# Two graph layers with layer norms on 8 cores: list gathers moved behind the adjacency stream, the last product in float32, and pair keys by integer operations

### What does this kernel compute?

```python
def _L0_gnn_ref(inst_feature, aggregator_matrix, rel_pair_index, Wq, bq, Wk, bk):
    ...
    q = (inst_feature[sub] @ Wq.T + bq).reshape(-1, HEADS, DK)
    k = (inst_feature[obj] @ Wk.T + bk).reshape(-1, HEADS, DK)
    att = ((q * k).sum(-1) / np.sqrt(DK)).T
    scores = jnp.zeros((HEADS, n, n)).at[:, sub, obj].set(att)
    scores = jnp.where((1.0 - aggregator_matrix).astype(bool)[None], -jnp.inf, scores)
    scores = scores.at[:, di, di].set(1e-07)
    attn = jax.nn.softmax(scores, axis=2)
    return (attn.sum(axis=0) / HEADS) @ inst_feature

def _L1_gnn_ref(x, Coefficient2, A):      # called with Coefficient2 = A = adj
    adj = adjacent_mat((A + A.T) * 0.5)   # D^-1/2 (adj + I) D^-1/2
    return (Coefficient2 @ adj) @ x

x = _layernorm(x + _L0_gnn_ref(x, adj, pairs, Wq, bq, Wk, bk))
x = _layernorm(x + _L1_gnn_ref(x, adj, adj))
```

### What was edited?

- The sync engine issues all 16 adj tiles first, then x and own_t. Pairs, roll and diag are loaded from ScalarE's queue.
- The first two list gathers (S0) wait for eight cast tiles. The second two (S1) wait for all tiles and go into the stage buffers instead of the two list buffers; the gathers of x come behind them. The weights, which share the stage buffers, wait for the sums of S1.
- The list sums move behind the matches, and so do edge_maps and the first add_rows; the matches are not interrupted by them. The lists of remaining neighbours are made in two batches of eight tiles instead of five.
- The pair keys are computed by VectorE in integers instead of by GpSimd in float32.
- w and u stay in float32: no split on GpSimd, one ScalarE copy instead of two, and one float32 product for three float16 ones in `own_y`; the correction (`du`, `dx`) and the gather of its weights (`row_hot` with w) are float32 too.
- Twelve of the sixteen list matrices move from VectorE to ScalarE.

The core of the diff:

```diff
...
-        w16 = sb("w16", [P, 2, NT, OWN], F16)
+        w_all = sb("w_all", [P, NT, OWN], F32)
...
-        BATCHES = ((0, 2), (2, 6), (6, 10), (10, 14), (14, 16))
...
+        BATCHES = ((0, 8), (8, 16))
...
-        SUM_AT = {12: S0, 13: S0 + 1}
...
-            for J in range(OT):
+            for J in range(NT):
                 load_tile(J)
-            sp.wait_ge(cleared, 1)
-            for part in (0, 32):
-                sp.dma_start(pair_i[part:part + QP], pairs.rearrange("(q n) c -> q n c", q=QP)).then_inc(pairs_in, 16)
-            sp.dma_start(roll_t[:], roll).then_inc(roll_in, 16)
-            sp.dma_start(diag_t[:], diag).then_inc(diag_in, 16)
-            for J in range(OT, NS):
...
-            for J in range(NS, NT):
-                load_tile(J)
-                if 6 <= J < 11:
-                    load_x(J - 6)
-                if 11 <= J < 11 + OT:
-                    sp.dma_start(own_t[:, J - 11, :], adj2[blk(J - 11), 1, :]).then_inc(l_in[J - 11], 16)
-                if J >= 11 + OT:
-                    load_x(J - 11 - OT + 5)
-            sp.wait_ge(cast, NT)
-            sp.wait_ge(found, NT)
+            for c in range(4):
+                load_x(c)
+            for b in range(OT):
+                sp.dma_start(own_t[:, b, :], adj2[blk(b), 1, :]).then_inc(l_in[b], 16)
+            for c in range(4, NT // 2):
+                load_x(c)
+            sp.wait_ge(summed, LIST_ORDER.index(S1 + 1) + 1)
...
                     pool.wait_ge(cleared, 3 + b)
+                elif k < RS:
+                    pool.wait_ge(cast, NT)
+                    pool.wait_ge(found, NT)
                 else:
-                    pool.wait_ge(summed, LIST_ORDER.index(k - OT) + 1)
-                pool.indirect_dma_start(lbuf[:, b, :], None, adj_both,
+                    pool.wait_ge(summed, LIST_ORDER.index(S0 + b) + 1)
+                pool.indirect_dma_start(lists[k], None, adj_both,
                                         bass.IndirectOffsetOnAxis(ap=u32(idx), axis=0),
                                         bounds_check=N - 1, oob_is_err=False).then_inc(l_in[k if k < RS else k - S1], 16)
...
-            def split_w(n):
-                pool.wait_ge(w_saved, n + 1)
-                pool.wait_ge(w_hi, n + 1)
-                dst = w16[:, 1, 2 * n:2 * n + 2, :].rearrange("p t i -> p (t i)")
-                hi = w16[:, 0, 2 * n:2 * n + 2, :].rearrange("p t i -> p (t i)")
-                pool.tensor_tensor(dst, w_f[:, n % 2, :], hi, ALU.subtract).then_inc(w_lo, 1)
-
-            def split_u(g):
-                if g == 0:
-                    pool.wait_ge(summed, LG)
-                for t in range(*NORMS[g]):
-                    pool.wait_ge(u_f32, t + 1)
-                    pool.tensor_tensor(ul[:, t, :], v32[:, t, :], uh[:, t, :], ALU.subtract).then_inc(u_lo, 1)
 
...
-            pair_keys()
             for b in range(OT):
                 pool.memset(lbuf[:, b, :], 0.0).then_inc(cleared, 1)
+            pool.wait_ge(cast, NT // 2)
             gather_list(S0)
             gather_list(S0 + 1)
+            gather_list(S1)
+            gather_list(S1 + 1)
             pool.wait_ge(cleared, 2)
             for t in range(6):
                 gather_x(t)
-            gather_list(S1)
-            gather_list(S1 + 1)
-            for t in range(6, 11):
-                gather_x(t)
             gather_list(RS)
             gather_list(RS + 1)
-            for t in range(11, 14):
-                gather_x(t)
+            gather_x(6)
             pool.wait_ge(pid_set, 1)
             pool.indirect_dma_start(e_pair[:], None, pairs,
                                     bass.IndirectOffsetOnAxis(ap=u32(e_pid[:, 0:1]), axis=0)).then_inc(pair_in, 16)
+            gather_x(7)
             pool.wait_ge(idx_set, 1)
+            pool.wait_ge(summed, LIST_ORDER.index(S1 + 1) + 1)
             for n, dst in enumerate((xi, xj)):
                 pool.indirect_dma_start(dst, None, x_pad,
                                         bass.IndirectOffsetOnAxis(ap=u32(e_idx[:, n:n + 1]), axis=0),
                                         ).then_inc(x_edges_in, 16)
-            gather_x(14)
...
-            split_w(0)
-            gather_x(15)
-            split_w(1)
-            gather_x(16)
-            split_w(2)
-            split_w(3)
-            gather_x(17)
-            gather_x(18)
-            split_u(0)
-            pool.wait_ge(share_mm, 1)
-            split_w(4)
-            split_w(5)
-            split_u(1)
-            split_w(6)
-            split_w(7)
-            split_u(2)
-            split_u(3)
+            for t in range(10, NT + ADD_GAP):
+                gather_x(t)
 
...
             def own_y(t):
-                pe.wait_ge(w_lo, t // 2 + 1)
-                pe.wait_ge(u_hi, t + 1)
+                pe.wait_ge(w_saved, t // 2 + 1)
+                pe.wait_ge(u_set, t + 1)
                 for b in range(OT):
-                    for k in range(2):
-                        pe.matmul(bank[:, b, :], w16[:, k, t, blk(b)], uh[:, t, :], start=(t == 0 and k == 0), stop=False)
-                pe.wait_ge(u_lo, t + 1)
-                for b in range(OT):
-                    pe.matmul(bank[:, b, :], w16[:, 0, t, blk(b)], ul[:, t, :], start=False, stop=False)
+                    last = pe.matmul(bank[:, b, :], w_all[:, t, blk(b)], v32[:, t, :], start=(t == 0), stop=(t == NT - 1))
+                    if t == NT - 1:
+                        last.then_inc(y_mm, 1)
...
             own_weights(6)
             own_weights(7)
+            row_sums(9)
+            own_y(0)
+            own_y(1)
+            pe.wait_ge(w_saved, NT // 2)
+            for t in range(NT):
+                last = pe.matmul(bank[:, 6, 0:OWN], row_hot[:, t, :], w_all[:, t, :], start=(t == 0), stop=(t == NT - 1))
+            last.then_inc(we_mm, 1)
             row_sums(10)
-            pe.wait_ge(w_lo, NT // 2)
-            for k in range(2):
-                for t in range(NT):
-                    last = pe.matmul(bank[:, 6, k * OWN:(k + 1) * OWN], row_hot[:, t, :], w16[:, k, t, :],
-                                     start=(t == 0), stop=(t == NT - 1))
-            last.then_inc(we_mm, 1)
+            own_y(2)
+            own_y(3)
             row_sums(11)
-            for t in range(4):
+            pe.wait_ge(we_out, 1)
+            pe.wait_ge(du_set, 1)
+            for b in range(OT):
+                pe.matmul(bank[:, b, :], we[:, blk(b)], du, start=False, stop=False)
+                pe.matmul(bank[:, b, :], own_hot[:, blk(b)], dx, start=False, stop=False)
+            own_y(4)
+            row_sums(12)
+            own_y(5)
+            row_sums(13)
+            own_y(6)
+            row_sums(14)
+            own_y(7)
+            row_sums(15)
+            for t in range(8, NT):
                 own_y(t)
-            row_sums(12)
...
             def save_w(n):
                 act.wait_ge(w_mm, n + 1)
-                act.copy(w16[:, 0, 2 * n:2 * n + 2, :].rearrange("p t i -> p (t i)"), bank[:, 6 + n % 2, :]).then_inc(w_hi, 1)
-                if n >= 2:
-                    act.wait_ge(w_lo, n - 1)
-                act.copy(w_f[:, n % 2, :], bank[:, 6 + n % 2, :]).then_inc(w_saved, 1)
+                if n == 6:
+                    act.wait_ge(share_mm, 1)
+                act.copy(w_all[:, 2 * n:2 * n + 2, :].rearrange("p t i -> p (t i)"), bank[:, 6 + n % 2, :]).then_inc(w_saved, 1)
+
+            def list_mats():
+                act.wait_ge(lw_set, 1)
+                for g in range(RS):
+                    for k, v in enumerate((l_tmp, l_dinv)):
+                        last = act.activation(r_list[:, g, k, :], ident[:], ACT.Copy, scale=v[:, g:g + 1])
+                last.then_inc(r_set, 1)
...
-                                       scale=row(U_FACTOR)[:, t:t + 1]).then_inc(u_hi, 1)
                         act.activation(v32[:, t, :], x1_own[:, t, :], ACT.Copy,
-                                       scale=row(U_FACTOR)[:, t:t + 1]).then_inc(u_f32, 1)
+                                       scale=row(U_FACTOR)[:, t:t + 1]).then_inc(u_set, 1)
                     else:
-                        act.activation(uh[:, t, :], v32[:, t, :], ACT.Identity, bias=nb, scale=scl).then_inc(u_hi, 1)
-                        act.activation(v32[:, t, :], v32[:, t, :], ACT.Identity, bias=nb, scale=scl).then_inc(u_f32, 1)
+                        act.activation(v32[:, t, :], v32[:, t, :], ACT.Identity, bias=nb, scale=scl).then_inc(u_set, 1)
...
+            def pair_keys():
+                M = 32 + QP
+                dve.wait_ge(roll_in, 16)
+                link(dve.tensor_scalar(unroll[:], roll_t[:], -1.0, float(N), ALU.mult, ALU.add))
+                dve.wait_ge(pairs_in, 32)
+                pair_2 = pair_i[0:M].rearrange("p n c -> p (n c)")
+                link(dve.tensor_scalar(pair_2, pair_2, unroll[0:M], None, ALU.add))
+                dve.tensor_scalar(pair_2, pair_2, N - 1, None, ALU.bitwise_and).then_inc(lo_set, 1)
```

(151 more changed lines are left out.)

187 lines of the change are left out of this document (73 added, 114 removed).

### Where does the old version spend its time?

One profiled execution on the slowest core, in us unless ns is written; L12 is line 12 of the kernel. 1 busy time (PEld: TensorE's weight loads), 2 busy tenths in 40 slices (PEclk: granted clock), 3 DMA queues, 4 the chain that ended last, 5 costly groups with the idle time before them and its releaser, 6 DMA issues.

```text
span 283.1 us, 3077 instructions; the slowest of 8 cores (275.8 to 283.1 us)
## 1 busy us (share of the span) xinstructions
PE 131.0 (46%) x1010; PEld 73.3 (26%) x1010; DVE 175.6 (62%) x470; ACT 117.1 (41%) x182; POOL 139.8 (49%) x108
## 2 busy tenths in 40 slices
PE   0112213223434348366710141949876902999940
PEld 0111001002213123111300111925563702544410
DVE  3499997238469865798970699502955870385250
ACT  1699605438877960000015002940363063027711
POOL 5799920002236878868885460350563686006320
PEclk9999999999999999675555555779998985899995
DMA  7999689999999699996887150330122200000002
GB/s 184 289 314 267 234 265 319 328 330 345 328 325 341 148 234 318 272 217 124 230 245 137 45 94 16 76 56 0 23 45 35 49 2 0 0 0 2 0 5 80
DMA packets 13875, 44.75 MB, mean 158 GB/s; under 512 B 3621, under 2 KB 3621, under 8 KB 11017
## 3 DMA queue, kind: packets, MB, share of 16 engines
q1 hardware_dynamic: 6748, 26.39, 28.2%
q0 software_dynamic: 7104, 18.09, 27.5%
HBM read 52.07 MB, written 0.52 MB: 186 GB/s over the span
## 4 chain that ended last, share of the span: by engine, by line
DVE 26%; DMA 26%; PE 20%; ACT 13%; POOL 7%; issue 5%; SPq 0%; POOLq 0%; ACTq 0%; DVEq 0%
DMA stage<-in_adj 17%; DMA lbuf<-in_adj,nbr_u 6%; DVE nbr_u L1083 5%; PE bank L640 4%; PE bank L703 3%; PE bank L675 3%; POOL lbuf L531 3%; DVE s_list L1139 2%; ACT a L883 2%; DMA e_pair<-in_pairs,e_pid 2%; ACT v L940 2%; POOL v L467 2%; PE bank L771 2%; PE bank L678 2%; DVE w L1221 2%
## 5 line engine op out<-in xcount | busy, mean ns | idle before, releaser
L467 POOL DMA_INDIRECT v<-in_x,nbr_u x32 | 54.1, 1690 | 53.0 <-issue 36.1
L1083 DVE FIND_INDEX8 nbr_u<-eights,stage 128x8 uint32<-128x2056 f32 x16 | 36.7, 2294 | 0.0
L531 POOL TENSOR_TENSOR lbuf<-v,own_t 128x512 f16<-128x512 f32 x16 | 18.4, 1157 | 25.1 <-ACT v L934 25.1
L883 ACT ACTIVATE a<-stage 128x2048 fp8e4<-128x2048 f32 x14 | 26.8, 1911 | 8.2 <-DMA stage<-in_adj 8.2
L486 POOL DMA_INDIRECT gbuf<-in_x,rest_i x16 | 16.7, 1041 | 26.9 <-PE bank L640 23.5
L640 PE MATMUL bank<-gbuf,spread 128*128 128x512 f32 x32 | 22.1, 784 | 1.6 <-DVE v L1183 1.6
L599 PE MATMUL bank<-ones_h,a 128*128 128x1 f16 x224 | 8.1, 166 | 29.0 <-ACT a L883 29.0
L658 PE MATMUL bank<-r_list,s_list 128*128 128x128 f16 x256 | 21.5, 239 | 0.0
L1082 DVE TENSOR_TENSOR stage<-stage,off_diag 128x128 f32<-128x128 f32 x16 | 5.2, 324 | 25.9 <-ACT a L883 19.7
L918 ACT ACTIVATE rows<-rows 128x4 f32<-128x4 f32 x4 | 0.8, 206 | 49.0 <-DVE rows L1227 49.0
L888 ACT ACTIVATE sgn<-bank,half_p 128x500 fp8e4<-128x500 f32 x20 | 12.5, 674 | 19.3 <-PE bank L609 19.3
(11 more groups left out here) (318 smaller groups left out, 352.6 us busy)
## 6 DMA issues: line engine op xcount, KB each, us to landing
stage<-in_adj SPq DMA_DIRECT2D x16, 1024.0 KB, 14.6
v<-in_x SPq DMA_DIRECT2D x8, 512.0 KB, 20.2
own_t<-in_adj SPq DMA_DIRECT2D x2, 1024.0 KB, 21.9
stage<-in_wq_t SPq DMA_DIRECT2D x1, 1024.0 KB, 7.8
stage<-in_wk_t SPq DMA_DIRECT2D x1, 1024.0 KB, 21.8
v<-in_x,nbr_u POOLq DMA_INDIRECT x32, 9.3
out_dram<-x_own SPq DMA_DIRECT2D x2, 256.0 KB, 2.7
gbuf<-in_x,rest_i POOLq DMA_INDIRECT x16, 6.5
```

Of the source, the lines that this page charges most:

```text
L467: pool.indirect_dma_start(v32[:, t, :], None, x_pad, bass.IndirectOffsetOnAxis(ap=u32(nbr_u[:, t, s:s + 1]), axis=0), bounds_check=N - 1, ...
L531: pool.tensor_tensor(ul[:, t, :], v32[:, t, :], uh[:, t, :], ALU.subtract).then_inc(u_lo, 1)
L883: act.activation(dst, stage[:, J % NS, 0:N], ACT.Copy, accum_out=row_sum[:, J:J + 1], saturate=False).then_inc(cast, 1)
L1083: dve.max_index(nbr_u[:, J, :], eights[:, 0, :], stage[:, J % NS, :]).then_inc(found, 1)
```

### How fast was the old version?

| | |
|---|---|
| time, median of 3 runs | 284.81 us (283.77 to 287.94) |
| the profiled execution's own time | 284.9 us |
| its span, slowest core (core 6) | 283.1 us (the cores: 275.8 to 283.1) |
| granted TensorE clock, mean by core | 0.834 to 0.857 |
| PE busy | 131.0 us (46%) |
| VectorE busy | 175.6 us (62%) |
| ScalarE busy | 117.1 us (41%) |
| GpSimd busy | 139.8 us (49%) |
| DMA | 44.75 MB, mean 158 GB/s |

### What was expected?

The prediction took the adj stream to bound the kernel until 91 us, then VectorE's matches and list sums, then TensorE. From 284.8 us it took minus 25, minus 6 and about minus 5 for core slip: 249 us, range 235 to 270.

### What happened to the run time?

Faster: a run takes 7.2% less time than it did.

The kernel after took 265.75 us (median of four runs, three of them at 264.76 to 265.82) against 286.15 us for the kernel before in the same measurement: ratio 0.928, 95% interval 0.918 to 0.938. It is faster by some 20 us. The forecast was 249 us.

What follows compares the result with a forecast made beforehand.

Steps and rivals of the forecast that it cites:

- minus 25 us up to the last list matrix: First two parts of the span, stream and matches: last list matrix at 146 to 150 us instead of 174.
- minus 6 behind it: Last part, led by TensorE: minus 16 for split waits, plus 10 for float32 products, a few us back; net minus 6.
- minus 5 for slack between the cores: Whole kernel: about 5 us less for cores slipping elsewhere, since the edge chain starts 35 us sooner.
- The stream: Adj stream until 91 us: 16 MB of adj and 4 MB of S0 lists take 65 to 68 us, ending some 17 us sooner.
- The wait inside the matches: VectorE's wait for the last S1 list (17.8 us to land) goes; matches run about 75 to 98 us, not 103 to 134.
- The x loads behind the stream: Behind the stream: some 25 MB of other data need 80 us but are wanted late; GpSimd's x gathers are interrupted less.
- The last list matrix: End of the part before TensorE leads: made at 146 to 150 us instead of 174, minus 25 us.
- The float32 part: TensorE's last part: own_y 7 us longer over 16 tiles, other products 3, waits for w and u splits minus 16; net minus 6.
- the other float32 products: TensorE's last part: float32 products other than own_y add 3 us.
- the waits for ScalarE's norms: TensorE's last part: a few us of the saved split waits come back as waits for ScalarE's norms.
- The other side: x gathers and lists behind the stream delay edge chain and row sums, float32 tail adds 10 us: 293 us; slower overall 0.05.

### Why the direction and the range of the prediction held and the size of the gain did not

The prediction was 249 us with a range of 235 to 270; the kernel after took 265.75 us against 286.15 us before. So the direction held, and the range with 4 us to spare, but the size of the gain (36 us forecast, 20 measured) did not. The forecast had minus 25 us up to the last list matrix, minus 6 behind it and minus 5 for slack between the cores, because the edge chain (the work on the live pairs, those that are edges of adj) would start 35 us sooner. The traces have minus 12.4 us up to the start of that chain and minus 6.8 behind it, and no run shows the 5 us.

**The main cause.** In both kernels the end is set by the chain of the live pairs, which starts with a gather of about 1 KB on GpSimd's queue. In the kernel before, this gather went out at 152.05 us although its index was ready at 141.8 us, because fourteen x steps (gathers of x rows, some 4.9 us a step) stood ahead of it in the queue. In the kernel after it stands behind seven, went out at 135.15 us (index ready at 122.3 us), and VectorE read the pairs 12.4 us earlier (158.1 to 145.75 us). From there to the end of the span it took 118.2 us instead of 125.0. 12.4 and 6.8 make up the 19.1 us by which the span shrank. Moving this gather ahead of three x steps, and changing nothing else, brought the kernel before from 284.2 to 276.7 us. In the kernel after, putting it back behind four more x steps cost 10 us (275.7 us, one run), and moving it further ahead, before two list gathers and one x step, gave another 8 us (257.5 us). These two are uncertain by some 3 us, as they were measured apart from the kernel after: by ratios to the kernel before of the same measurement they are 13 and 6 us. The place in the queue and the earlier index work together. With the gather moved up in the kernel before, GpSimd waited 5.6 us for the index; to go out at 135.15 us it also needed the index that the shorter stream and matches had ready 19.5 us sooner.

**The stream, forecast to end 17 us sooner.** It ended 8.7 us sooner (last search at 90.2 instead of 98.9 us). The forecast sized the stream by bytes and bandwidth alone. Two other things counted. VectorE's first search began at 20.3 us instead of 10.4, since it now stood behind the keys, which waited for `roll` to land at 14.9 us and then took 5.1 us. A tile buffer is only free after its search, so loads paused: the rate fell to 181 and 130 GB/s in the third and fourth of the 40 slices of the span. With the keys back on GpSimd the last search ended at 86.4 us, 3.8 us earlier. The rest is ScalarE, by the trace, which does more for a tile than cast it. Its timeline late in the stream of the kernel after:

```profile
79.05 1.25 ACT L813 ACTIVATE sgn<-bank,half_p 128x500 fp8e4<-128x500 f32 x2 [1.21 <-PE bank L540]
80.19 1.08 ACT L818 ACTIVATE at_own<-bank 128x512 fp8e4<-128x512 f32 x2
81.14 1.93 ACT L808 ACTIVATE a<-stage 128x2048 fp8e4<-128x2048 f32 x1
82.94 0.22 ACT L808 ACTIVATION_READ_ACCUMULATOR a<-stage 128x1 f32 x1
84.37 1.25 ACT L813 ACTIVATE sgn<-bank,half_p 128x500 fp8e4<-128x500 f32 x2 [1.21 <-PE bank L540]
```

From one sign pair to the next it takes 5.3 us here: cast, a wait of 1.2 us for TensorE, signs, own columns. Without the own columns it is 4.3 us (the casts at 39.2, 43.5, 47.8 and 52.2 us). A tile of 1 MB at 310 GB/s takes 3.4 us. These tiles go at ScalarE's pace, not at that of DMA: over fourteen tiles ScalarE waited 2.1 us for a tile to land, against 8.2 us in the kernel before. That is read from the trace; no run changed ScalarE's order.

**The wait inside the matches, forecast to give 25 us together with the stream.** This is the step that failed most. The wait was smaller than forecast: the list took 17.8 us to land, but VectorE stood idle for the two lists for only 4.2 and 1.1 us, as it matched meanwhile:

```profile
114.76 2.29 DVE L1139 SCALAR_TENSOR_TENSOR s_list<-lbuf 128x2048 fp8e4<-128x2048 f32 x1 [4.18 <-DMA lbuf<-in_adj,nbr_u]
...
120.83 2.29 DVE L1139 SCALAR_TENSOR_TENSOR s_list<-lbuf 128x2048 fp8e4<-128x2048 f32 x1 [1.11 <-DMA lbuf<-in_adj,nbr_u]
```

Without list sums among them the twenty matches took 19.3 us (94.9 to 114.3 us) instead of 28.4 (105.9 to 134.3 us). But the price of a wait is what depends on its end, and after the matches the chain went on to a queue that was busy until 152 us whatever VectorE did. In the kernel before, with the two sums moved out of the matches and nothing else changed, the matches ended 7.7 us sooner and the index of the live pairs was ready 3.4 us sooner, but the gather of the pairs still went out at 155.3 us, and the kernel took 286.7 us against 284.2. The gain of 20 us that VectorE had at the end of the matches shrank to 12.4 us in the queue and in the landing (10.6 us for this transfer instead of 6.0).

**The x loads behind the stream, forecast as wanted late.** They were wanted at once: in the kernel after GpSimd began the x steps at 93.6 us and then stood idle for 9.5 us, until 110.2 us, for its first x gather to land, with x, own_t and the S1 lists under way. The gather of the pairs stands behind these steps in its queue. What this wait cost was not tried.

**The last list matrix, forecast at 146 to 150 us.** It was made at 176.9 us, against 174.0 before: no gain at all. In the kernel after VectorE's program reads the pairs ahead of five of the eight list sums (2.3 us each); before, two were left. It stood idle for 18 us although none of the five depends on the pairs and the data of three, the second S1 sum and both own sums, had landed by 108 us. The product that collects the row facts also became float32, 7.0 us instead of 0.6. The forecast took this milestone for the one that leads to the end. It isn't: the edge projection, which ran for 9 us between the second and the third of the eight own_weights before, is now done ahead of it, and the last of own_weights came 16.8 us sooner all the same (225.8 to 209.05 us).

**The float32 part, forecast at minus 6 us.** The net held. Alone in the kernel before it gave about 5 us (277.6 and 279.7 us against 283.5). A tile of own_y takes 1.72 us, as the sum had it: "239.19 12.89 PE bank L606 x30" in the chain of waits is 0.43 us a record, four records a tile. The wait of 11.9 us for GpSimd's split of w is gone, and TensorE is busy without a gap from 209 to 252 us. That the net came out is in part luck: the other float32 products were forecast to add 3 us and add 9 (row facts 7.0 instead of 0.6 us, gather of the weights 6.9 instead of 5.4, correction 3.4 instead of 2.2), and the waits for ScalarE's norms that were to take back a few us did not come.

**The other side.** The forecast's strongest way to a slower kernel, 293 us, was that x gathers and lists, all behind the stream now, hold up the edge chain. That mechanism is in the trace (18 us of idle time on VectorE). Moving the gather of the pairs ahead of the lists and one x step won back 8 us of it; the kernel was not slower, as more stood ahead of the gather before the change.

### What carries over to other kernels?

When an engine issues gathers in program order, look for the one that a long chain hangs on, and compare the time its index is ready with the time it goes out: a gap with "issue" in brackets means that the gather waited in the queue and for nothing else, and moving one instruction can be worth much (7.6 us of 284 here). Before pricing a wait, follow what its end releases to the next engine's queue; if that queue is busy anyway, removing the wait gives nothing until the queue is cleared as well. And sum a streaming stage not only by bytes but by each engine's work for a tile, with the first tile's start apart.

### What did the runs show of the hardware?

- A transfer of about 1 KB (one gather of pairs) took from 3.0 to 10.6 us from its issue to its landing: 10.6 us at 135 us in the kernel after, right behind two list gathers and an x step; 3.1 us at 124 us with the lists put behind it; 3.0 us at 154 us, behind four more x steps. In the kernel before, moved to right behind two list gathers, it took 9.4 us. The Trainium skill, "DMA: Bandwidth & Descriptors", section "Anatomy of one DMA — SWDGE (gpsimd) path", gives a fixed cost of about 2.0 us and a part by bytes for one DMA issued from GpSimd. The shortest landings here are 1 us above that, and the longest five times it. The long ones follow list gathers closely, so the traffic ahead is the likely cause, but no run varied it alone.
- Small float32 products cost far more than their columns say. The sixteen products of 128x128 by 128x11 took 7.0 us in float32 and 0.6 us in float16, at a granted clock of 0.50 (1.2 GHz) in both kernels, as these rows show (minimum, median and maximum ns; after, then before):

```profile
L613 PEld LDWEIGHTS bank<-a,sgn x32: 286/333/333, 153.9 to 160.5; 128*128 128x128 f32 x32
L613 PE MATMUL bank<-a,sgn x32: 367/367/386, 153.9 to 160.6; 128*128 128x11 f32 x32
```

```profile
L683 PEld LDWEIGHTS bank<-a,sgn x16: 103/104/117, 164.6 to 165.0; 128*128 128x128 f16 x16
L683 PE MATMUL bank<-a,sgn x16: 172/173/194, 164.6 to 165.0; 128*128 128x11 f16 x16
```

A float32 product is two records, each with its own weight load of 0.29 to 0.33 us in place of one of 0.10 us. The records overlap and follow each other every 0.22 us (7.0 us for 32), against 0.04 us in float16. At the full clock of 2.4 GHz (granted 1.00) the weight load of a float32 record took 0.19 us; there a record with 512 columns took 0.43 us, which hides it, and one with 256 columns 0.22 us (6.91 us for 32), little more than the load. So with few columns the load is the likely limit, and with 11 columns it stands in the edge chain.
